# The edge filters of an image moved behind the output projection, their two results read by two engines

**Profile.** How to read it: one execution, slowest core, us unless ns; L and a number is a source line. 1 busy time by engine, 2 the same in 40 slices (tenths; PEclk the granted TensorE clock), 3 DMA queues, 4 the chain that set the end, 5 groups by cost and what they waited for, 6 DMA issues and landing times. The chain is left out here.

```text
span 1454.6 us, 34314 instructions
## 1 busy us (share of the span) xinstructions
PE 1398.6 (96%) x11796; PEld 1301.2 (89%) x11796; DVE 1132.0 (78%) x2670; ACT 476.3 (33%) x1588; POOL 420.0 (29%) x404
## 2 busy tenths in 40 slices
PE   4899999999999999969999999999999999999996
PEld 3699999999999999969999999999999999999994
DVE  5677888877788777768878878887888788878854
ACT  3466556556655556572210011001100110011014
POOL 2555555555555555541000000000000000000007
PEclk9899999999999999989999999999999999999998
DMA  7855555455455554352000000000000000000000
GB/s 207 185 125 125 125 120 117 115 115 114 115 117 119 115 124 106 74 150 84 30 8 1 7 7 7 0 7 7 7 0 7 7 7 0 7 7 7 0 8 15
DMA packets 90249, 91.00 MB, mean 63 GB/s; under 512 B 13016, under 2 KB 85467, under 8 KB 90203
## 3 DMA queue, kind: packets, MB, share of 16 engines
q1 hardware_dynamic: 75075, 72.47, 20.6%
q10 hardware_dynamic: 13752, 13.73, 4.0%
q0 software_dynamic: 1376, 4.20, 0.8%
HBM read 39.99 MB, written 8.43 MB: 33 GB/s over the span
## 5 line engine op out<-in xcount | busy, mean ns | idle before, releaser
L1770 PE MATMUL bank<-me,mx_hi 128*128 128x384 f32 x2048 | 532.7, 341 | 0.0
L1770 PEld LDWEIGHTS bank<-me,mx_hi 128*128 128x128 f32 x2048 | 370.2, 188 | 19.6 <-DVE mx_lo L470 0.3
L1623 DVE SCALAR_TENSOR_TENSOR part<-bank,share,part 128x384 f32<-128x384 f32 x448 | 276.1, 617 | 115.8 <-PE bank L1770 101.3
L1770 PE MATMUL bank<-me,mx_lo 128*128 128x384 f32 x1024 | 345.0, 337 | 0.0
L750 POOL TENSOR_TENSOR rotated<-own_part,other_part 128x512 f32<-128x512 f32 x128 | 163.6, 1300 | 253.3 <-DVE other_part L1054 163.6
L852 ACT ACTIVATE prob<-masked,neg_max 128x128 f32<-128x128 f32 x512 | 198.0, 391 | 4.8 <-DVE neg_max L1068 4.8
L1770 PEld LDWEIGHTS bank<-me,mx_lo 128*128 128x128 f32 x1024 | 192.5, 188 | 0.0
L1666 DVE SCALAR_TENSOR_TENSOR out_part<-bank,share_n,out_part 128x256 f32<-128x256 f32 x392 | 169.8, 478 | 11.4 <-PE bank L1815 7.2
L1507 POOL TENSOR_TENSOR work<-out_part 128x512 f32<-128x512 f32 x14 | 18.0, 1287 | 526.0 <-DVE out_part L1666 526.0
L1276 PE MATMUL bank<-x_hi,w_hi 128*128 128x256 f32 x512 | 151.9, 297 | 0.0
L755 POOL TENSOR_TENSOR prob<-prob,inv_total 128x512 f32<-128x512 f32 x128 | 139.1, 1101 | 36.1 <-DVE inv_total L1074 36.1
(11 more groups left out here) (189 smaller groups left out, 2768.5 us busy)
## 6 DMA issues: line engine op xcount, KB each, us to landing
qk<-rotated SPq DMA_DIRECT2D x512, 64.0 KB, 2.1
stack<-padded SPq DMA_DIRECT2D x45, 288.0 KB
x_in<-in_x ACTq DMA_DIRECT2D x16, 768.0 KB, 9.2
v_cross<-v SPq DMA_DIRECT2D x128, 64.0 KB, 2.0
padded<-gray SPq DMA_DIRECT2D x15, 258.0 KB, 2.6
out<-work POOLq DMA_DIRECT2D x14, 256.0 KB, 2.6
work<-in_w_moe SPq DMA_DIRECT2D x9, 384.0 KB, 4.1
raw<-in_w_moe SPq DMA_DIRECT2D x7, 384.0 KB, 3.3
```

The lines of the kernel that those rows point to most:

```text
L1623: nc.vector.scalar_tensor_tensor(out=(qkv if e == EXPERTS - 1 else part)[:, t, :], in0=src, scalar=by, in1=part[:, t, :], op0=ALU.mult, op ...
L1770: last = nc.tensor.matmul(dst, s[:, ct, t * P:(t + 1) * P], w[:, e, ct, :], start=(n == 0), stop=(n == 3 * CT - 1))
```

**Starting point.**

| | us |
|---|---|
| median of 3 runs (lowest to highest) | 1457.31 (1454.82 to 1458.45) |
| the profiled execution, its own time | 1456.28 |
| span of the profiled execution | 1454.6 |
| busy: TensorE matmul | 1398.6 (96%) |
| busy: TensorE weight load | 1301.2 (89%) |
| busy: VectorE | 1132.0 (78%) |
| busy: ScalarE | 476.3 (33%) |
| busy: GpSimd | 420.0 (29%) |

**Reference program.**

```python
gray = jnp.einsum('bchw,c->bhw', x, w)[:, None]
edges = lax.conv_general_dilated(gray, scharr, window_strides=(1, 1), padding='SAME', ...)   # 2 filters
h = jnp.sqrt(jnp.square(edges)).sum(axis=1) / 2                 # |edge 0| + |edge 1|
...
qkv = rms_norm(layernorm(h)) @ w_qkv.T                          # 16 heads of 64
q, k = apply_rope(q, cos, sin), apply_rope(k, cos, sin)
attn = softmax(where(mask, q @ k.T * scale, NEG))               # causal, a window of 64
h = h + (attn @ v).reshape(B, T, H * D) @ w_out.T
h = h + ffn(layernorm(h))                                       # 16 experts, mixed by shares
```

**Patch.** Three things change in the passes for images 0 to 13 (those with `edges`). On TensorE, the filters of image n+2 stood in group 0 ahead of the output projection of the previous group; they now stand behind it, right ahead of the value products (`attend`) of group 0, which open group 1. ScalarE took the absolute values of both filters; it now takes only the first one's. The second one's are taken by VectorE, with a bitwise and, at the end of its group 0, behind the reciprocal `inverse_total(n, 3)`. The wait for both of them stood ahead of the value products; it now stands between their first and second pair of heads.

```diff
@@ scalar, body
                     exponent(n, 2 * g + 2)
                     transposed(n, 2 * g + 1)
                     if edges and g == 0:
-                        edge_size(n + 2, (0, 1))
+                        edge_size(n + 2, (0,))
                     if edges and g == GROUPS - 1:
                         split_x(n + 2, bank[0])
                     exponent(n, 2 * g + 3)
@@ vector
+            def second_size(f):
+                dve.wait_ge(conv_done, f + 1)
+                dve.wait_ge(h_done, f)
+                nc.vector.tensor_scalar(abs_e[:, 1, :, :].bitcast(U32),
+                                        bank[1][:, :].bitcast(U32).rearrange("p (t c) -> p t c", t=TT),
+                                        0x7FFFFFFF, None, ALU.bitwise_and).then_inc(abs_done, 1)
@@ vector, body
                     inverse_total(n, 2 * g + 3)
+                    if edges and g == 0:
+                        second_size(n + 2)
                     if load and g == 2:
                         gray_blue(n + 3)
@@ tensor
-            def attend(n, g, turned=None):
+            def attend(n, g, turned=None, sized=None):
...
                 for pair in range(2):
                     if pair and turned is not None:
                         pe.wait_ge(x_lo_done, turned)
+                    if pair and sized is not None:
+                        pe.wait_ge(abs_done, sized)
                     for first, count in ((0, 2), (2, 1), (3, 1)):
@@ tensor, body
-                    if edges and g == 1:
-                        pe.wait_ge(abs_done, 2 * (n + 2) + 2)
                     scores_ready(n, g + 1)
                     if g:
-                        attend(n, g - 1)
+                        attend(n, g - 1, sized=2 * (n + 2) + 2 if edges and g == 1 else None)
                     elif not first:
-                        attend(n - 1, GROUPS - 1, n + 2)
+                        attend(n - 1, GROUPS - 1, turned=n + 2)
...
                     transpose_p(n, 2 * g + 1)
-                    if edges and g == 0:
-                        convolve(n + 2)
                     if edges and g == GROUPS - 1:
                         transpose_x(n + 2)
                     if g:
                         project_out(n, g - 1)
                     elif not first:
                         project_out(n - 1, GROUPS - 1)
+                    if edges and g == 0:
+                        convolve(n + 2)
```

**Estimate beforehand.** TensorE was taken as the bound where the change acts: 14 standstills of 2.65 us make 37 us, less a little over 1 us in the first pass, so 36 us on 1457 us: 1493 us, range 1485 to 1508 us.

**Outcome.** Run time went up by 4.3%.

| | before | after |
|---|---|---|
| median | 1456.82 us (4 runs, 1454.82 to 1458.45) | 1519.47 us (4 runs, 1517.61 to 1520.84) |
| ratio to before, 95% interval | | 1.0427, 1.0412 to 1.0442 |
| mean granted clock of the profiled execution | 0.989 | 0.965 |

The kernel became 62.7 us slower, above the range of the prediction (1485 to 1508 us). TensorE lost time in two ways. The page after shows both: less of the span is busy, yet the busy time grew by 29.6 us (1398.6 to 1428.2) with the same 11796 matmuls. The last row is the value products' group: busy time and mean length, then TensorE's idle time before them and the part of it that VectorE's read ended.

What follows compares the result with a forecast made beforehand.

Steps and rivals of the forecast that it cites:

- the wait: TensorE, after the first pair of value products, stands still 2.65 us in each of 14 passes, 36 us in all.
- The direction: Whole kernel: slower, chance 0.95; within 0.3% 0.03; faster by over 0.3% 0.02.
- the claim that TensorE bounds these passes so that a wait adds in full: Where the change acts, TensorE's matmuls leave no gap, so a wait in its program adds its full time.
- The chain that ends the wait: Filters, ScalarE's read, pair 3's exponentials, VectorE's reciprocal, then its read of the second filter, ending at 222.2 us.
- The step that failed: Clock in the new gaps: expected to stay, as at 1.00 with TensorE idle over half of 5 us; no loss added.
- of the harmless kind: TensorE's new gaps taken as ones that leave the clock at 1.00, unlike two times 2 us at 0.67 and 0.50.
- The case in which every gap is charged: Each of TensorE's 14 gaps also loses 1.7 us of clock: 24 us more, 1517 us.

**Why the prediction was right on the wait and wrong on the clock.**

The main cause: VectorE's read of the second filter was queued behind a reciprocal that waits for ScalarE's exponentials, so TensorE, which had been busy without a gap, stood still for some 2.6 us a pass in twelve of 14 passes (2.16 and 0.60 us in the other two), and in those twelve its clock then fell to half. With the read moved ahead of the reciprocal, and nothing else changed, the kernel took 1460.07 us in place of 1519.47, 3.6 us above the kernel before (1456.47 us in the same rounds).

The direction, and the claim that TensorE bounds these passes so that a wait adds in full: right. The second pass, with its clock untouched, waited 0.41 and 2.16 us and grew by 2.62 us, from 37.91 to 40.53 us.

The chain that ends the wait (filters, ScalarE's read, exponentials, reciprocal, VectorE's read): as forecast. The reciprocal began 2.16 us after ScalarE's read, where 2.1 us had been worked out. The wait was forecast as 2.65 us a pass and 36 us in all. Measured were up to 2.64 us a pass and 34.2 us in all, less the 1.4 us that TensorE had waited in the first pass before, 32.8 us. Of the 3 us between, 2 are the first pass, where TensorE was held by a transfer (1.78 us) while the reads went on, and waited for them only 0.60 us more; half a microsecond is the second pass (0.41 us for a transfer, then 2.16). The Trainium skill, page "TensorE: Matmul & The Clock Gate", section "Architectural detail: the array is 16× 32×32, not 1× 128×128", says that ScalarE and VectorE take their queues strictly in order. The trace agrees: the read began at 234.66 us, though its data were there from about 232.2 us.

The step that failed: the prediction put the loss of clock at nothing, since it took the new gaps to be "of the harmless kind"; it came to some 25 us. The step rested on one stretch of the kernel before, 635 to 640 us, with TensorE busy for 2.18 of 5 us and a clock of 1.00. The longest wait that ended in it was 1.80 us, shorter than the 2.65 us forecast. The stretches right behind it tell otherwise (length, busy time of TensorE; the third value from the end is the clock), and so do the waits in them:

```profile
640.00:645.00 5.00, 1.75 (x10) 1.78 (x11) 4.45 (x9) 4.26 (x12) 3.04 (x3) 0.88 0.49 155
645.00:650.00 5.00, 2.64 (x15) 2.26 (x14) 4.59 (x10) 2.20 (x10) 3.01 (x2) 0.78 0.46 142
650.00:660.00 10.00, 8.85 (x80) 7.73 (x78) 5.94 (x10) 6.30 (x11) 4.63 (x3) 0.66 0.50 155
```

```profile
637.27 0.44 PE L1355 MATMUL bank<-prob_t,v 128*64 128x128 f32 x4 [1.80 <-ACT prob_t L860]
643.25 0.59 PE L1418 MATMUL bank<-sim_sq,ones 128*128 128x16 f32 x4 [4.27 <-issue]
649.72 0.56 PE L479 MATMUL bank<-ident,m_xn 128*128 128x128 f32 x3 [2.36 <-DVE sim_sq L1121]
```

The clock held past the wait of 1.80 us, fell to 0.50 behind the one of 4.27 us, was back at 1.00 from 648 to 650 us, and fell again behind one of 2.36 us. So the row on which the step rested was no evidence that a gap of 2.65 us is free. The case in which every gap is charged had been worked out as 1517 us and set aside. It is close to the 1519.47 us that came, in part by luck: 14 falls of 1.7 us had been counted, and there were 12; by the length of the passes they cost 1.5 or 2.7 us each, 2.1 on average, which makes 25 us.

That the clock does not fall without the idle time, and that neither the place of the filters nor the time lost brings it down by itself, is shown. With the filters at their new place and VectorE's read moved ahead of the reciprocal (gaps of 0.3 us, 1460.07 us) the clock stayed at 1.00 from 72 to 630 us. With the order of the changed kernel and 21 needless dense matmuls in the gap it stayed at 1.00 too, and the kernel took 1495.53 us, 23.9 less. With both reads on ScalarE at the new place (gaps of up to 0.7 us, 1464.79 us), and with the late read but the filters at their old place (gaps of up to 1.0 us, 1474.53 us), it stayed at 1.00 as well. Not tried was a gap of 2.6 us with dense matmuls on both sides, so whether the narrow ones around it (32 and 64 columns wide) help to bring the clock down stays open. The Trainium skill, page "TensorE: Matmul & The Clock Gate", section "HAM oscillation — how this bites in real kernels", describes a like pattern, a loop in which a wait for a transfer of some 3 to 5 us throttles TensorE anew in each round and the matmuls behind it start at the lower clock. The trace agrees on the pattern, which 12 of 14 passes show, but here waits of 2.45 to 2.64 us were enough, and in six of the twelve the clock fell only after TensorE had gone on.

The sum: 32.8 us of waits for the reads, 2.2 us of waits for a transfer in the first two passes, which the kernel before did not have, and 25 us of clock in the passes are 60 of 62.7 us. Another 1.7 us lie at the end of the stage: from its first wait there to the first matmul of the experts it took 36.2 us (689.25 to 725.4) where it had taken 34.5 (628.61 to 663.1), and the clock of the last 40 us was 0.72 after 0.85. Some 1 us is left. What decides between a gap that costs the clock and one that doesn't stays open: none of the runs made a gap between 1.0 and 2.16 us in these passes, and a single gap of 2.16 us kept the clock where twelve of 2.45 to 2.64 us lost it.

The change gave no gain even with the gap small: with VectorE's read ahead of the reciprocal the kernel was 3.6 us slower than before, with both reads on ScalarE 8.3 us. In the kernel before TensorE ran 1.6 us of output projection while the filters were read, and did not wait in the steady passes. Behind the output projection only the first pair of value products, some 0.6 us, covers the read.

**What to carry to other kernels.**

When work is handed to a second engine to shorten a wait, look at what stands ahead of it in that engine's own program: here a read of 0.69 us came 2.3 us late because it was queued behind a reciprocal, and moving it up one place was worth 59 us. Keep independent matmuls between a result and the wait for its evacuation, that is, for its being read out of PSUM. Price a new standstill of a busy TensorE twice, as the wait and as the clock behind it, multiplied by the rounds of the loop: here gaps of up to 1.0 us cost only themselves, and gaps of 2.45 to 2.64 us cost some 2.1 us more each. A stretch in which the clock survived some idle time says nothing of a longer gap; read the lengths of the waits in it and the stretches behind it.

**What the hardware showed that was not expected.**

Twelve standstills of 2.45 to 2.64 us in an otherwise busy TensorE each brought the granted clock from 1.00 to 0.50; one of 2.16 us did not, and gaps of up to 1.0 us, once a pass, never did in 14 passes. The cost was not the same each time: the passes so hit took 43.2 and 42.05 us in turn, against 40.53 us with the clock full, though the wait in them was the same 2.64 us. In the first kind the clock was already down when TensorE went on and came back some 6 us after that (235.41 to about 241.5 us); in the others it fell just after and was back within 4 us (193.36 to about 197 us).

The length of the gap is not all that counts. With the filters back at their old place, a wait of 2.19 us at the end of the stage, ended at 654.48 us and preceded within 10 us by waits of 0.39, 0.94 and 0.82 us, was followed by a fall to 0.50, where the single one of 2.16 us kept 1.00. What else counts no run here isolates.
